# Top-16 pair search of a product-key layer: 83 candidates from lists sorted to 8, with 64 sums moved to GpSimd

### What does this kernel compute?

```python
sim = jnp.einsum('pbnhd,hkpd->pbnhk', q, keys)           # two lists of 32 scores for each head
sx, ix = jax.lax.top_k(sim[0], 16)
sy, iy = jax.lax.top_k(sim[1], 16)
all_scores = (sx[..., :, None] + sy[..., None, :]).reshape(B, N, HEADS, 256)
all_indices = (ix[..., :, None] * 32 + iy[..., None, :]).reshape(B, N, HEADS, 256)
scores, pk = jax.lax.top_k(all_scores, 16)
indices = jnp.take_along_axis(all_indices, pk, axis=-1)
h = jnp.einsum('bnd,bnhkd->bnhk', xn, table_down[indices])
h = jax.nn.gelu(h, approximate=False) * jax.nn.softmax(scores, axis=-1)
out = jnp.einsum('bnhk,bnhkd->bnd', h, table_up[indices])
```

### What was edited?

Only the best 8 of each list are still found. The candidates are now: every score of the first list plus the best of the second (32), every score of the second list except its best plus the best of the first (32, one of them set to the lowest number), and 19 sums of the entries 1 to 7 of both. GpSimd makes the 64 sums of the first two kinds between its two pairs of products, and VectorE the 19. Only the second list has something removed: its best, with a vector whose other seven entries match nothing. The margin of the threshold was taken from the 16th and 1st entries of the lists and is now worked out from the 16th sum and the best keys, in a chain of small steps; the best sum is read from the sorted result and not added again. Two semaphores are new (rest_ok from VectorE to GpSimd, sums_ok back). LOOP_ALIGN is 0 and adds nothing.

```diff
--- before.py
+++ after.py
@@ -61,11 +61,13 @@
 OUT_SLOTS = (4, 5, 6, 7)
 D_SLOTS = (0, 3, 5, 7)
 BIG = 2.0 ** 60
+LOOP_ALIGN = 0
 
 HB = ((1, 2, 4, 5), (4, 5, 6, 7))
 RING = 3
 AHEAD = 3
 LOWEST = -3.0e38
+HIGHEST = 3.0e38
 SLACK = 2.0 ** -21
 LN_EPS = 1e-5
 DEN_EPS = 1e-6
@@ -83,8 +85,8 @@
 
 
 
-PAIRS = [(0, 1, 1, 15), (1, 1, 0, 8), (2, 1, 0, 5), (3, 1, 0, 4), (4, 1, 0, 3), (5, 3, 0, 2), (8, 8, 0, 1)]
-NCAND = sum(na * nb for _, na, _, nb in PAIRS)
+PAIRS = [(1, 1, 1, 7), (2, 1, 1, 4), (3, 1, 1, 3), (4, 1, 1, 2), (5, 3, 1, 1)]
+NCAND = 2 * KEYS + sum(na * nb for _, na, _, nb in PAIRS)
 
 
 def comes(t):
@@ -224,15 +226,17 @@
         xn_tile = [wk(P) for _ in range(2)]
         x2_tile = [wk(P) for _ in range(2)]
         sim = [wk(512).rearrange("p (h s k) -> p h s k", h=FH, s=2) for _ in range(2)]
-        top = [wk(256).rearrange("p (h s k) -> p h s k", h=FH, s=2) for _ in range(2)]
-        rest = wk(512).rearrange("p (h s k) -> p h s k", h=FH, s=2)
+        top = [wk(128).rearrange("p (h s k) -> p h s k", h=FH, s=2) for _ in range(2)]
+        ybest = wk(FH * 8).rearrange("p (h k) -> p h k", h=FH)
+        rest = wk(FH * KEYS).rearrange("p (h k) -> p h k", h=FH)
         cand = wk(FH * NCAND).rearrange("p (h k) -> p h k", h=FH)
         cand2 = wk(FH * NCAND).rearrange("p (h k) -> p h k", h=FH)
         best = wk(FH * 16).rearrange("p (h k) -> p h k", h=FH)
         gap = wk(FH * 15).rearrange("p (h k) -> p h k", h=FH)
         egap = wk(FH * 15).rearrange("p (h k) -> p h k", h=FH)
-        smax, mag, zsum, lnz = (wk(FH) for _ in range(4))
-        mag2 = wk(FH * 2).rearrange("p (h s) -> p h s", h=FH)
+        smax = best[:, :, 0]
+        low = wk(FH * 2).rearrange("p (h s) -> p h s", h=FH)
+        xmag, ymag, mag, zsum, lnz = (wk(FH) for _ in range(5))
         tau, cutb, nbias, xshift = ([wk(FH) for _ in range(2)] for _ in range(4))
         uv = wk(ND * 64).rearrange("p (h s k) -> p h s k", h=ND, s=2)
         euv = wk(ND * 64).rearrange("p (h s k) -> p h s k", h=ND, s=2)
@@ -272,7 +276,7 @@
 
             "xn_hi_ok", "xn_lo_ok", "hid_full", "hid_done",
 
-            "xn_in", "x2_in", "sim_mm", "sim_evac", "split_ok", "sp_turned", "sp_evac", "tau_ok", "gap_ok", "gap_exp",
+            "xn_in", "x2_in", "sim_mm", "sim_evac", "split_ok", "sp_turned", "sp_evac", "rest_ok", "sums_ok", "tau_ok", "gap_ok", "gap_exp",
             "sum_ok", "ln_ok", "bias_ok", "uv_sub", "uv_exp", "a_fill", "a_pen", "a_acc", "a_exp", "a_turned",
             "d_fill", "d_wgt", "d_cut", "d_sum", "d_turned", "ct_used", "out_mm", "var_ok", "rstd_step", "rstd_ok",
             "res_ok", "stored0", "stored1")}
@@ -415,6 +419,14 @@
                 g.tensor_tensor(split[q][:, :, 1, :], whole, split[q][:, :, 0, :].bitcast(F32),
                                 ALU.subtract).then_inc(S["split_ok"], 1)
 
+            def best_sums(t, q):
+
+                pool.wait_ge(S["rest_ok"], t + 1)
+                g.tensor_tensor(cand[:, :, 0:KEYS], sim[q][:, :, 0, :],
+                                top[q][:, :, 1, 0:1].broadcast_to([P, FH, KEYS]), ALU.add).then_inc(S["sums_ok"], 1)
+                g.tensor_tensor(cand[:, :, KEYS:2 * KEYS], rest,
+                                top[q][:, :, 0, 0:1].broadcast_to([P, FH, KEYS]), ALU.add).then_inc(S["sums_ok"], 1)
+
             def shift(t, q):
 
                 pool.wait_ge(S["bias_ok"], t + 1)
@@ -454,6 +466,8 @@
 
             def tile(t, q, first, then=None):
                 products(t, 0)
+                if comes(t + 1):
+                    best_sums(t + 1, 1 - q)
                 products(t, 1)
                 add_heads(t, 0)
                 if comes(t + 2):
@@ -473,6 +487,7 @@
             copy_xn(0, 0)
             copy_xn(1, 1)
             split_scores(0, 0)
+            best_sums(0, 0)
             split_xn(2)
             split_xn(3)
             split_scores(1, 1)
@@ -1044,6 +1059,8 @@
 
             for name, credit in (("norm_done", 6), ("kv_ok", 2), ("a_done", 4), ("ax_ok", 2)):
                 dve.sem_inc(S[name], credit)
+            for _ in range(LOOP_ALIGN):
+                dve.sem_inc(passed, 1)
 
 
             dve.wait_ge(S["ident_ok"], 1)
@@ -1209,12 +1226,6 @@
             fence(dve, STAGES)
 
 
-            def halves(fn):
-                for h in range(FH):
-                    for s in range(2):
-                        ins = fn(h, s)
-                step.mark(ins)
-
             def heads(fn):
                 for h in range(FH):
                     ins = fn(h)
@@ -1230,21 +1241,19 @@
                         ins = v.max(top[q][:, h, s, 0:8], sim[q][:, h, s, :])
                 step.mark(ins)
 
-            def drop8(t, q):
+            def best_y(t, q):
+                step.settle(dve)
+                step.mark(v.tensor_copy(ybest[:, :, 0:1], top[q][:, :, 1, 0:1]))
+
+            def drop_y(t, q):
                 step.settle_apart(dve, passed)
-                halves(lambda h, s: v.match_replace(out=rest[:, h, s, :], in_to_replace=top[q][:, h, s, 0:8],
-                                                    in_values=sim[q][:, h, s, :], imm_value=LOWEST))
-
-            def next8(t, q):
-                step.settle_apart(dve, passed)
-                halves(lambda h, s: v.max(top[q][:, h, s, 8:16], rest[:, h, s, :]))
+                for h in range(FH):
+                    ins = v.match_replace(out=rest[:, h, :], in_to_replace=ybest[:, h, :],
+                                          in_values=sim[q][:, h, 1, :], imm_value=LOWEST)
+                ins.then_inc(S["rest_ok"], 1)
 
             def pair_sums(t, q):
-                step.settle(dve)
-
-                v.scalar_tensor_tensor(out=mag2, in0=top[q][:, :, :, 15], scalar=-1.0, in1=top[q][:, :, :, 0],
-                                       op0=ALU.mult, op1=ALU.max)
-                at = 0
+                at = 2 * KEYS
                 for a0, na, b0, nb in PAIRS:
                     ins = v.tensor_tensor(
                         cand[:, :, at:at + na * nb].rearrange("p h (a b) -> p h a b", b=nb),
@@ -1254,6 +1263,7 @@
                 step.mark(ins)
 
             def pairs8(t, q):
+                need_apart(dve, S["sums_ok"], 2 * (t + 1), passed)
                 step.settle_apart(dve, passed)
                 heads(lambda h: v.max(best[:, h, 0:8], cand[:, h, :]))
 
@@ -1263,18 +1273,24 @@
                                                 in_values=cand[:, h, :], imm_value=LOWEST))
 
             def pairs_next8(t, q):
+                step.settle_apart(dve, passed)
+                heads(lambda h: v.max(best[:, h, 8:16], cand2[:, h, :]))
+
+            def cuts(t, q):
+
                 step.settle(dve)
-                v.tensor_tensor(smax, top[q][:, :, 0, 0], top[q][:, :, 1, 0], ALU.add)
-                v.tensor_tensor(mag, mag2[:, :, 0], mag2[:, :, 1], ALU.add)
-                heads(lambda h: v.max(best[:, h, 8:16], cand2[:, h, :]))
-
-            def cuts(t, q):
-
+                step.mark(v.tensor_tensor(low, top[q][:, :, :, 0], best[:, :, 15:16].broadcast_to([P, FH, 2]),
+                                          ALU.subtract))
+                v.tensor_tensor(gap, best[:, :, 1:16], best[:, :, 0:1].broadcast_to([P, FH, 15]),
+                                ALU.subtract).then_inc(S["gap_ok"], 1)
                 step.settle(dve)
-                step.mark(v.scalar_tensor_tensor(out=tau[q], in0=mag, scalar=-SLACK, in1=best[:, :, 14],
+                v.tensor_tensor(xmag, low[:, :, 1], top[q][:, :, 0, 0], ALU.max)
+                step.mark(v.tensor_tensor(ymag, low[:, :, 0], top[q][:, :, 1, 0], ALU.max))
+                step.settle(dve)
+                step.mark(v.tensor_tensor(mag, xmag, ymag, ALU.add))
+                step.settle(dve)
+                step.mark(v.scalar_tensor_tensor(out=tau[q], in0=mag, scalar=-SLACK, in1=best[:, :, 15],
                                                  op0=ALU.mult, op1=ALU.add))
-                v.tensor_tensor(gap, best[:, :, 0:15], smax.unsqueeze(2).broadcast_to([P, FH, 15]),
-                                ALU.subtract).then_inc(S["gap_ok"], 1)
                 step.settle(dve)
                 v.tensor_scalar(cutb[q], tau[q], BIG, None, ALU.mult).then_inc(S["tau_ok"], 1)
 
@@ -1327,10 +1343,9 @@
                 nxt, r = t + 1, 1 - q
                 more = comes(nxt)
                 if more:
-                    drop8(nxt, r)
+                    best_y(nxt, r)
+                    drop_y(nxt, r)
                 d_cut(t, q, 0)
-                if more:
-                    next8(nxt, r)
                 if not first:
                     times_hidden(t - 1, r, 1, t0)
                 if more:
@@ -1369,9 +1384,10 @@
                 t0 = grp * TG
                 step.turn(0, at, 0)
                 if not grp:
+                    step.mark(v.memset(ybest, HIGHEST))
                     for part in range(2):
                         best8(0, 0, part)
```

(2 more changed lines are left out.)

### What did one profiled run look like?

How to read it: one execution, slowest core, us unless ns; L and a number is a source line. 1 busy time by engine, 2 the same in 40 slices (tenths; PEclk the granted TensorE clock), 3 DMA queues, 4 the chain that set the end, 5 groups by cost and what they waited for, 6 DMA issues and landing times. The chain is left out here.

```text
span 886.7 us, 19622 instructions
## 1 busy us (share of the span) xinstructions
PE 821.7 (93%) x4467; PEld 594.6 (67%) x4467; DVE 684.2 (77%) x4161; ACT 715.1 (81%) x1239; POOL 387.2 (44%) x507
## 2 busy tenths in 40 slices
PE   5896889989868899999999999988999999999997
PEld 4332556656426677787787778766778778878875
DVE  3355666853167399999999999914999999999982
ACT  3785463445686799999999998959999999999996
POOL 0100005323022356665655656623656566565552
PEclk9998999999888899999999999999999999999999
DMA  8000000000000000000000000000000000000000
GB/s 211 1 0 0 0 1 0 0 1 0 0 0 1 1 1 4 7 3 3 6 3 3 6 3 4 5 7 0 2 8 4 3 6 3 3 6 3 3 4 10
DMA packets 13978, 7.24 MB, mean 8 GB/s; under 512 B 1373, under 2 KB 13809, under 8 KB 13937
## 3 DMA queue, kind: packets, MB, share of 16 engines
q1 hardware_dynamic: 13936, 6.78, 2.8%
HBM read 4.68 MB, written 2.10 MB: 8 GB/s over the span
## 5 line engine op out<-in xcount | busy, mean ns | idle before, releaser
L509 PE MATMUL ps<-ident,arena 128*128 128x128 f32 x1933 | 294.2, 275 | 9.5 <-DMA arena<-in_x 9.1
L509 PEld LDWEIGHTS ps<-ident,arena 128*128 128x128 f32 x1933 | 242.3, 142 | 57.9 <-issue 15.1
L960 ACT ACTIVATE arena<-ps,arena 128x512 bf16<-128x512 f32 x384 | 269.2, 702 | 9.6 <-PE ps L697 9.4
L967 ACT ACTIVATE arena<-ps,arena 128x512 f32<-128x512 f32 x384 | 271.0, 706 | 0.5 <-PE ps L703 0.3
L697 PE MATMUL ps<-sel,att_lo 128*128 128x512 f32 x384 | 199.3, 520 | 7.1 <-DVE att_lo L1296 3.4
L445 POOL TENSOR_TENSOR arena<-arena 128x512 f32<-128x512 f32 x64 | 81.8, 1278 | 187.0 <-DVE arena L1303 187.0
L703 PE MATMUL ps<-arena,neg_ident 128*128 128x512 bf16 x384 | 146.7, 382 | 1.9 <-ACT arena L960 1.9
L436 POOL TENSOR_TENSOR arena<-arena 128x512 f32<-128x512 f32 x128 | 131.4, 1051 | 11.2 <-PE ps L509 6.3
L1303 DVE SCALAR_TENSOR_TENSOR arena<-ps,arena 128x512 f32<-128x512 f32 x128 | 95.3, 745 | 35.0 <-PE ps L506 35.0
L697 PEld LDWEIGHTS ps<-sel,att_lo 128*128 128x128 f32 x384 | 73.3, 191 | 51.6 <-ACT arena L967 41.4
L1235 DVE MATCH_REPLACE8 arena<-arena 128x32 f32<-128x32 f32 x512 | 82.9, 176 | 0.0
(11 more groups left out here) (186 smaller groups left out, 1421.4 us busy)
## 6 DMA issues: line engine op xcount, KB each, us to landing
arena<-in_x SPq DMA_DIRECT2D x4, 512.0 KB, 6.2
out<-arena SPq DMA_DIRECT2D x32, 64.0 KB, 1.5
arena<-in_table_down SPq DMA_DIRECT2D x1, 512.0 KB
arena<-in_ffn_wq SPq DMA_DIRECT2D x1, 512.0 KB, 7.1
w<-in_W SPq DMA_DIRECT2D x2, 256.0 KB, 5.7
up<-in_table_up SPq DMA_DIRECT2D x1, 512.0 KB, 6.0
wsq<-in_squares SPq DMA_DIRECT2D x1, 320.0 KB
arena<-in_keys SPq DMA_DIRECT2D x2, 64.0 KB
```

Source lines behind the costliest of these rows:

```text
L509: return mm(dst, src, idn, is_transpose=True, start=start, stop=stop, skip_group_check=True)
L960: f(pen[n % 2], ps[:, n % RING, :], ACT.Relu, bias=cutb[q][:, h:h + 1], scale=-BIG).then_inc(S["a_pen"], 1)
L967: f(mexp[n % 2], ps[:, n % RING, :], ACT.Exp, bias=nbias[q][:, h:h + 1]).then_inc(S["a_exp"], 1)
```

### How long did it take before?

| From the profile and the trace before | |
|---|---|
| busy in the span: PE, ScalarE (ACT), VectorE (DVE), GpSimd (POOL) | 821.7, 715.1, 684.2, 387.2 us |
| busy in the 100 us from 400 to 500: PE, ACT, DVE, POOL | 99.78, 95.51, 98.60, 61.74 us |
| granted PE clock there | 1.00 |
| one tile (a GpSimd add at 462.50, the same one at 479.46) | 16.96 us |
| removal of 8 from 16 lists, 472.32 to 474.90 (start to next start) | 2.58 us |
| next 8 of 16 lists, 475.56 to 477.05 | 1.49 us |
| seven pair sums, 477.74 to 478.62 | 0.88 us |
| a single 8-number step of the threshold (L1274, L1279) | 0.17 us |
| wait of ACT's gap exponential for VectorE, 400 to 560 | 6.2 us, 9 times |
| GpSimd's wait for VectorE's cuts there | 51.0 us, 19 times |

### Did it help?

Change in run time: +2.4%.

The kernel got slower: 907.41 us median (906.41 to 908.42) against 885.19 us (884.26 to 886.5), a ratio of 1.0243 with a 95% interval of 1.0225 to 1.0261. The profiled span went from 886.7 to 905.0 us.

What follows compares the result with a forecast made beforehand. The prediction took a loop from TensorE's fill over VectorE's cut and ScalarE's logarithm to the next fill as the bound: 1.24 - 0.93 = 0.31 us a tile, 9 us over 30 tiles, 885.9 to about 894.5 us; forecast 894 us, range 880 to 901.

Steps and rivals of the forecast that it cites:

- the sign: Whole kernel: slower, with a chance of 0.60, against 0.22 for faster and 0.18 for within 0.3%.
- VectorE looks like the bound: Tile loop: VectorE is busy 98.6% of a tile of about 16.97 us, so it looks like the bound.
- a loop from TensorE's fill over the cut and the logarithm to the next fill: Tile loop: this chain of fill, cut, logarithm and fill grows by 0.31 us, over 30 tiles 9 us.
- 1.24 us added behind the cut: VectorE between the second D cut and the weight sum: 1.24 us of work is added in each tile.
- The price of 1.04 ns for each number more: Three sweeps behind the cut: 34 numbers more cost 0.28 us a sweep, 0.85 us in all.
- the two small sums ahead of the second maxima: VectorE behind the second D cut: two small sums go, which takes away 0.27 us.
- The steps of the threshold: Behind the cut: the bound's chain of dependent 8-number steps grows by about 0.66 us, from steps of 0.17 us.
- At most 0.93 us is gained there: At the second D cut, which waits for TensorE's fill: earlier savings bring at most 0.93 us a tile.
- a saving of 0.5 us: VectorE ahead of the second D cut: the change takes away some 0.5 us of pair sums per tile.
- GpSimd's two sums fit into its waits: GpSimd in the tile loop: its two new sums, some 1.3 us, fit into its waits.
- The sum: Tile loop: 1.24 - 0.93 = 0.31 us more a tile, so 885.9 becomes about 894.5 us.
- The way to the other side, 881 us: Cheaper small steps and an earlier fill bring the logarithm 0.15 us sooner a tile: 881 us; chance of faster 0.22.

### Why the prediction had the sign right and the size wrong

The main cause of the measured loss, 907.4 us against 885.2 us: the change adds 1.34 us a tile to VectorE's chain behind the second cut of a D head, and what it saves lies ahead of that cut, where only 0.67 us of it could be used. The chain closes a loop through ScalarE's logarithm and TensorE's next fills, so about 0.7 us a tile showed. That the added work behind the cut is the cause is shown by taking away either of its two parts: with the three sweeps back at 49 numbers (0.85 us a tile) the changed kernel took 883.4 us, with the margin of the threshold in one step (0.77 us a tile) 884.5 us, though all else of the change, the slowed pair sums too, stayed. Of the 22 us, 8 need the slowed pair sums as well: without VectorE's pair sums the kernel took 899.5 us.

**VectorE looks like the bound, but its total isn't what counts (right for the changed kernel).** It was 98.6% busy before. The prediction said that the time is set by a loop from TensorE's fill over the cut and the logarithm to the next fill. With the five pair sums moved from ahead of the cut to behind it, the kernel took 969.6 us, 62 us more than the changed kernel, though VectorE had no more to do (the sums were slowed by GpSimd there too, 2.1 us against 2.6 us). With those sums gone altogether VectorE had 2.5 us a tile less to do, and 2.19 us of that became a wait for the fill: 899.5 us, 7.9 us less. In the kernel before it was otherwise: from 330 to 550 us VectorE waited 0.2 us in all, and its cut started 0.97 us behind the landed fill, so there its own work filled the tile. The loop took over when that 0.97 us was used up.

**1.24 us added behind the cut (nearly right).** Measured 1.34 us, 7.19 to 8.53 us from the cut to the weight sum. The price of 1.04 ns for each number more held: eight maxima of 49 took 0.97 us, of 83 1.26 us, which is 1.07 ns. The two lengths that the prediction gives for it, 1.58 us for sixteen maxima of 32 and 0.97 us for eight of 49, divided as they stand would have made 1.3 ns, as each holds the full length of its last instruction. The three sweeps grew by 0.85 us, and the two small sums ahead of the second maxima, 0.27 us, are gone. The steps of the threshold were put at 0.66 us more and measured 0.77 us: from the first of them to the product with the hidden values 0.40 us before (467.20 to 467.60) and 1.17 us after (470.17 to 471.34). Each of the later steps, which waits for the one ahead of it, starts 0.20 us behind it (470.54, 470.74, 470.94, 471.14), where the estimate took the 0.17 us that such a step lasts.

**"At most 0.93 us is gained there" was taken as gained in full (wrong, and the term that failed).** The gain is what the cut can start sooner, at most until TensorE's fill has landed. The pair sums ahead of the cut were counted as a saving of 0.5 us. They became 1.7 us longer: 0.88 us for seven before, 2.55 us for five after (479.25 to 481.80). Since the second maxima are gone, VectorE reaches the sums while GpSimd is at its own sums and products, and these tensor-tensor instructions with two SBUF inputs waited for GpSimd's: 188 ns for 32 numbers before, 1058 ns after. So the cut started 0.30 us behind the landed fill instead of 0.04 us, as it does where the sums are gone, and 0.67 us was gained instead of 0.93. This term carried 8 of the 13 us by which the forecast fell short: without VectorE's sums the changed kernel took 899.5 us, without GpSimd's 64 sums 900.0 us. The 0.10 us more behind the cut make some 3 us over 30 tiles, an estimate; the 2 us that are left no run accounts for. The prediction also left out the copy of the second list's best (0.32 us until the removal behind it starts) and a new wait of 0.30 us for TensorE's turned sums. Both lie ahead of the cut and would have cost nothing with quick pair sums.

**"GpSimd's two sums fit into its waits" (half right).** They do, for GpSimd: they take 1.2 us, and from 330 to 550 us VectorE never waited on their semaphore. But VectorE's five pair sums now run beside them and beside the products behind them. Without GpSimd's two sums VectorE's still ran beside the products and took 1.70 us, which ended before the fill had landed. The Trainium skill, page "SBUF — State Buffer", section "Who interferes with whom", tells which pairs of instructions contend, those of VectorE with two SBUF inputs against those of GpSimd that read SBUF; by that rule the seven sums were safe before, as GpSimd's products had ended at 476.87 and the sums began at 477.74, and the trace agrees.

**The sum.** Forecast 1.24 - 0.93 = 0.31 us a tile, measured 1.34 - 0.67 = 0.67 us in the tile read closely and 21.4 us over the two groups. The forecast was 894 us in a range of 880 to 901; 907.4 us lies outside.

**The way to the other side, 881 us (did not happen).** It needed cheap small steps and a fill that lands earlier. The steps cost more than estimated, not less, and from the logarithm to the next second D fill it took 7.99 us both before and after. With the margin in one step it was 884.5 us, the same as before to 0.1%. Even with VectorE's sums, the margin steps and 34 of the 83 candidates left out together the kernel took 876.3 us, with TensorE busy all of the time from 400 to 500 us.

### What carries over to other kernels?

Find the landed input that the saved work runs into, and count a saving ahead of it only up to that point, and work added behind it in full: on one engine, 2.5 us a tile taken out ahead of the cut gave 7.9 us of the kernel, and 0.8 us a tile taken out behind it gave 22.9 us. An engine's busy share doesn't tell the two apart. When instructions move in time on VectorE, look at what GpSimd does at the new time, above all for VectorE instructions that read two tensors from SBUF. Here sorting that cost 2.8 us a tile (half of the removals and the second maxima) was cheaper than the wider candidate set and the longer chain of eight-number steps that replaced it, because at most 0.93 us of the sorting could come off the loop.

### What did the runs show of the hardware?

A small VectorE sum with two SBUF inputs beside a GpSimd product or addition took about as long as what was left of GpSimd's instruction: 1058 ns for 32 numbers beside a product of 1.05 us, and 1.26 us for 24 numbers beside an addition of 1.28 us. GpSimd's own were not longer for it: its products took 1051 ns on average before, where VectorE's sums came behind them, and 1050 ns in the changed kernel. The maxima and replacements, with one tensor input, weren't slowed: a removal of 8 from 32 numbers takes 177 ns in both traces, also beside GpSimd's products. The cut, with one input from PSUM and one from SBUF, took 0.75 us beside GpSimd's products (477.59 in the changed kernel), as before. What of GpSimd's instruction holds VectorE's (its reads or its writes) no run here tells apart.
